# Attention sums copied unscaled by ScalarE, 1/sum moved into the moving selection, output bias carried by a row of the values' bank

## The edit

ScalarE copies the value sums of both groups out of their banks unscaled. VectorE multiplies a second selection by 1/sum as soon as it has the reciprocal, and the selection matmuls take that product as their moving operand. Row R = 8 of each bank of values is filled once with the output bias; its scores are zero, so its sum of exps is PC = 154, and the new selection holds 154 in that row. The tanh has no bias any more.

```diff
--- before.py
+++ after.py
@@ -42,7 +42,8 @@
 
 C_ID = 0
 C_SEL = C_ID + 128
-C_SEL2 = C_SEL + NB
+C_OUT = C_SEL + NB
+C_SEL2 = C_OUT + NB
 C_FOLD = C_SEL2 + NB
 C_MASK = C_FOLD + B
 C_OWN = C_MASK + 2
@@ -63,7 +64,10 @@
         for half in range(2):
             row = 32 * (pair // NP) + 2 * (pair % NP) + half
             c[row, C_SEL + half * NC + pair] = 1
+            c[row, C_OUT + half * NC + pair] = 1
             c[row, C_SEL2 + 2 * pair + half] = 1
+
+    c[R, C_OUT:C_OUT + NB] = PC
     for r in range(128):
         c[r, C_FOLD + r % B] = 1.0 / T
     c[32:, C_MASK + 0] = -1
@@ -94,6 +98,7 @@
         cst = sb("cst", [128, C_ALL], F32)
         ident = cst[:, C_ID:C_ID + 128]
         sel = cst[:, C_SEL:C_SEL + NB]
+        sel_out = cst[:, C_OUT:C_OUT + NB]
         sel2 = cst[:, C_SEL2:C_SEL2 + NB]
         fold = cst[:, C_FOLD:C_FOLD + B]
         big = cst[:, C_BIG:C_BIG + PC]
@@ -124,7 +129,7 @@
         b3 = sb("b3", [128, J, 4, 32], BF16)
         ones = sb("ones", [128, 128], BF16)
         onesf = sb("onesf", [B, 128], F32)
-        bo = sb("bo", [128, 1], F32)
+        bo = sb("bo", [128, 128], F32)
         ew = sb("ew", [128, E, 128], F32)
         eb = sb("eb", [128, E], F32)
         gw = sb("gw", [128, E], F32)
@@ -142,6 +147,8 @@
         masked = [sb(f"masked{g}", [128, PC], F32) for g in range(G)]
         den = [sb(f"den{g}", [128, 1], F32) for g in range(G)]
         rden = [sb(f"rden{g}", [128, 1], F32) for g in range(G)]
+
+        share = [sb(f"share{g}", [128, NB], F32) for g in range(G)]
 
         aw = [sb(f"aw{g}", [128, PAD + 2 * NB], F32) for g in range(G)]
         vs = [sb(f"vs{g}", [128, 128], F32) for g in range(G)]
@@ -224,10 +231,11 @@
         s_ex = sem("exp_ready")
         s_dn = sem("exp_summed")
         s_rd = sem("rden_ready")
+        s_sh = sem("shares_ready")
         s_eT = sem("exp_transposed")
         s_a = sem("weights_placed")
         s_vl = sem("values_ready")
-        s_vs = [sem(f"values_scaled{g}") for g in range(G)]
+        s_vs = sem("values_copied_out")
         s_aT = sem("attn_transposed")
         s_at = sem("attn_ready")
         s_xa = sem("xa_loaded")
@@ -344,9 +352,10 @@
 
         @block.gpsimd
         def _(pool):
+            pool.memset(bo[:, :], 0.0).then_inc(s_pm, 1)
             pool.memset(mhalf[:, :], -0.5).then_inc(s_pm, 1)
             pool.memset(zsum[:, :], 0.0).then_inc(s_zs, 1)
-            pool.wait_ge(s_pm, 1)
+            pool.wait_ge(s_pm, 2)
 
             def pack_tails(g):
                 for n in range(2):
@@ -413,7 +422,8 @@
             act.dma_start(xa[:, :], x_tb[0:128, :]).then_inc(s_xa, 16)
             act.dma_start(bi[:, :, :], b_ih).then_inc(s_bw, 16)
             act.dma_start(bh[:, :, :], b_hh).then_inc(s_bw, 16)
-            act.dma_start(bo[:, :], b_out).then_inc(s_bw, 16)
+            act.wait_ge(s_pm, 1)
+            act.dma_start(bo[R:R + 1, :], b_out.rearrange("h one -> one h")).then_inc(s_bw, 16)
             act.dma_start(wf[:, :, :], w_gates).then_inc(s_w, 16)
 
             def copy_xT(n):
@@ -475,15 +485,13 @@
                 act.wait_ge(s_c, k + 1)
                 act.activation(tc[g][:, :], c2[g], ACT.Tanh, scale=0.5).then_inc(s_tc, 1)
 
-            def scale_values(t):
-
-                act.wait_ge(s_vl, 2 * t + 1)
-                act.wait_ge(s_rd, 2 * t + 1)
-                act.activation(vs[0][:, :], ps_val[0], ACT.Copy, scale=rden[0][:, 0:1]).then_inc(s_vs[0], 1)
+            def copy_values(k, g):
+                act.wait_ge(s_vl, k + 1)
+                act.copy(vs[g][:, :], ps_val[g]).then_inc(s_vs, 1)
 
             def attn(k, t, g):
                 act.wait_ge(s_aT, k + 1)
-                act.activation(attn_all[:, t, g * NB:(g + 1) * NB], ps_atT[g], ACT.Tanh, bias=bo[:, 0:1])\
+                act.activation(attn_all[:, t, g * NB:(g + 1) * NB], ps_atT[g], ACT.Tanh)\
                     .then_inc(s_at, 1)
 
             act.wait_ge(s_bw, 48)
@@ -510,8 +518,9 @@
                     copy_x_rows(n + 2)
                 if t % 2 == 1 and n + 3 < STEPS2:
                     copy_xT(n + 3)
-                scale_values(t)
+                copy_values(2 * t, 0)
                 attn(2 * t, t, 0)
+                copy_values(2 * t + 1, 1)
             attn(TURNS - 1, T - 1, 1)
             store_z(STEPS2 - 2)
             store_z(STEPS2 - 1)
@@ -604,6 +613,11 @@
             ln1_stats(3)
             ln1_mean_var(3)
 
+
+            for g in range(G):
+                dve.memset(ps_row[g], 0.0).then_inc(s_ms, 1)
+                dve.tensor_copy(ps_val[g], bo[:, :]).then_inc(s_ms, 1)
+
             def row_max(k, g):
                 dve.wait_ge(s_sc, k + 1)
 
@@ -633,14 +647,11 @@
                 dve.wait_ge(s_ex, k + 1)
                 dve.tensor_reduce(den[g][:, :], expo[g][:, :], AX_X, ALU.add).then_inc(s_dn, 1)
 
-            def one_over_sum(k, g):
+            def shares(k, g):
                 dve.wait_ge(s_dn, k + 1)
                 dve.reciprocal(rden[g][:, :], den[g][:, :]).then_inc(s_rd, 1)
-
-            def scale_values(k, g):
-                dve.wait_ge(s_vl, k + 1)
                 dve.wait_ge(s_rd, k + 1)
-                dve.tensor_scalar(vs[g][:, :], ps_val[g], rden[g][:, 0:1], None, ALU.mult).then_inc(s_vs[g], 1)
+                dve.tensor_scalar(share[g][:, :], sel_out, rden[g][:, 0:1], None, ALU.mult).then_inc(s_sh, 1)
 
             def ln2_add(n):
                 dve.wait_ge(s_yT, n + 1)
@@ -666,8 +677,6 @@
             for t in range(T):
                 n = t // 2
                 ka, kb = 2 * t, 2 * t + 1
-                if t >= 1:
-                    scale_values(kb - 2, 1)
                 for g in range(G):
                     c_terms(2 * t + g, g)
                     h_out(2 * t + g, g)
@@ -682,16 +691,15 @@
                 if t % 2 == 1 and n + 4 < STEPS2:
                     ln1_stats(n + 4)
                     ln1_mean_var(n + 4)
-                one_over_sum(ka, 0)
+                shares(ka, 0)
                 place_weights(kb, 1)
                 sum_exp(kb, 1)
-                one_over_sum(kb, 1)
+                shares(kb, 1)
                 if t % 2 == 0 and n >= 2:
                     ln2_apply(n - 2)
                 if t % 2 == 1 and n >= 1:
                     ln2_stats(n - 1)
                     ln2_mean_var(n - 1)
-            scale_values(TURNS - 1, 1)
             ln2_apply(STEPS2 - 2)
             ln2_add(STEPS2 - 1)
             ln2_stats(STEPS2 - 1)
@@ -889,9 +897,10 @@
                 return last
 
             def transpose_attn(k, g):
-                pe.wait_ge(s_vs[g], k // G + 1)
+                pe.wait_ge(s_vs, k + 1)
+                pe.wait_ge(s_sh, k + 1)
                 for q in range(J):
-                    last = mm(ps_atT[g][quadrant(q), :], vs[g][:, quadrant(q)], sel, start=False, stop=True,
+                    last = mm(ps_atT[g][quadrant(q), :], vs[g][:, quadrant(q)], share[g][:, :], start=False, stop=True,
                               skip_group_check=True)
                 last.then_inc(s_aT, 1)
 
@@ -913,6 +922,7 @@
             for g in range(G):
                 open_gates(g)
             pe.wait_ge(s_vc, 10)
+            pe.wait_ge(s_ms, 3 * G + 1)
 
             for t in range(T):
                 n = t // 2
```

## The program it belongs to

```python
def step(carry, x_t):                                  # 128 steps, each needs the last
    h, c, attn = carry
    gates = concat([x_t, attn]) @ W_ih.T + b_ih + h @ W_hh.T + b_hh
    i, f, g, o = split(gates, 4)
    c = sigmoid(f) * c + sigmoid(i) * tanh(g)
    h = sigmoid(o) * tanh(c)
    alpha = softmax(einsum('bc,bsc->bs', h @ Wq.T, context))   # 77 positions
    ctx = einsum('bs,bsc->bc', alpha, context)
    attn = tanh(concat([ctx, h]) @ Wout.T + b_out)
    return (h, c, attn), attn

x = x + scan(step, layernorm(x))          # x: 64 x 128 x 128
x = x + mixture_of_experts(layernorm(x))  # top 2 of 8 experts, gelu, averaged gating
```

## The kernel as it stood

| | |
|---|---|
| median of 3 runs | 1180.73 us (1180.47 to 1182.45) |
| profiled execution | 1184.74 us, span 1182.9 us |
| TensorE matmul busy | 1125.5 us (95%) |
| VectorE busy | 726.3 us (61%) |
| ScalarE busy | 571.2 us (48%) |
| GpSimd busy | 237.7 us (20%) |
| chain that ended last | TensorE 78%, VectorE 10%, ScalarE 6%, issue 3% |

### One profiled run, no edit

The page is one execution under the profiler, slowest core; times in us unless marked ns, Lnnn a source line. Parts: engine busy times, 40 slices in busy tenths (PEclk is TensorE's granted clock), DMA queues, the critical chain, the costliest instruction groups (busy, mean ns, idle before and its releaser), DMA issues.

```text
span 1182.9 us, 71453 instructions
## 1 busy us (share of the span) xinstructions
PE 1125.5 (95%) x31806; PEld 761.2 (64%) x31806; DVE 726.3 (61%) x3351; ACT 571.2 (48%) x1869; POOL 237.7 (20%) x584
## 2 busy tenths in 40 slices
PE   5999999999999999999999999999999999979998
PEld 2666666666766676667666666666666666644443
DVE  4455555655555555555555555555555555549998
ACT  1344444444444444444444444444444444439887
POOL 1011111111111111111011111111111111019997
PEclk9999999999999999999999999999999999989999
DMA  5211111111111111111111111111111111001222
GB/s 231 61 49 48 42 44 49 39 48 49 48 48 47 40 48 38 49 49 49 46 44 48 44 38 49 48 49 49 47 43 45 47 39 47 26 22 50 76 72 72
DMA packets 71524, 61.47 MB, mean 52 GB/s; under 512 B 8368, under 2 KB 57776, under 8 KB 70704
## 3 DMA queue, kind: packets, MB, share of 16 engines
q1 hardware_dynamic: 70496, 55.47, 14.7%
q10 hardware_dynamic: 720, 1.44, 0.3%
HBM read 35.91 MB, written 20.97 MB: 48 GB/s over the span
## 4 chain that ended last, share of the span: by engine, by line
PE 78%; DVE 10%; ACT 6%; issue 3%; POOL 0%; POOLq 0%
PE bank L886 17%; PE bank L861 16%; PE bank L984 9%; PE bank L879 7%; PE bank L842 7%; PE bank L849 5%; PE bank L787 5%; PE bank L894 3%; PE bank L869 3%; DVE aw L623 3%; ACT expo L456 2%; PE bank L785 2%; PE bank L872 2%; DVE masked L610 2%; ACT tg L463 2%
## 5 line engine op out<-in xcount | busy, mean ns | idle before, releaser
L861 PE MATMUL bank<-keys,hT 128*8 128x154 f32 (+3 forms) x8192 | 325.8, 295 | 10.2 <-DVE hT L630 3.3
L886 PE MATMUL bank<-vals,aw 128*8 128x128 f32 (+3 forms) x8192 | 309.5, 272 | 2.0 <-issue 1.9
L861 PEld LDWEIGHTS bank<-keys,hT 128*8 128x8 f32 (+3 forms) x8192 | 186.8, 89 | 102.7 <-DVE hT L630 45.2
L456 ACT ACTIVATE expo<-masked,neg_max 128x154 f32<-128x154 f32 x256 | 108.7, 425 | 225.2 <-DVE neg_max L610 225.2
L886 PEld LDWEIGHTS bank<-vals,aw 128*8 128x8 f32 (+3 forms) x8192 | 206.2, 88 | 6.1 <-issue 4.1
L463 ACT ACTIVATE tg<-bank 128x128 f32<-128x128 f32 x256 | 70.9, 277 | 112.9 <-PE bank L842 112.8
L371 POOL TENSOR_TENSOR zsum<-zsum,z 128x128 f32<-128x128 f32 x64 | 29.2, 456 | 444.9 <-DVE z L663 444.9
L634 DVE TENSOR_REDUCE den<-expo 128x1 f32<-128x154 f32 x256 | 79.1, 309 | 63.0 <-ACT expo L456 63.0
L486 ACT ACTIVATE ctx_attn<-bank,bo 128x32 f32<-128x32 f32 x256 | 73.6, 287 | 85.5 <-PE bank L894 84.9
L984 PE MATMUL bank<-zT,ew 128*128 128x512 f32 x256 | 114.8, 602 | 0.0
L842 PE MATMUL bank<-wg,ctx_attn 128*32 128x128 f32 x2032 | 109.5, 279 | 4.2 <-ACT ctx_attn L486 0.8
(11 more groups left out here) (106 smaller groups left out, 1750.0 us busy)
## 6 DMA issues: line engine op xcount, KB each, us to landing
x_gate_rows<-x_rows SPq DMA_DIRECT2D x64, 256.0 KB, 2.8
x_gates<-x_gate_rows SPq DMA_DIRECT2D x256, 64.0 KB, 2.1
ctx_attn<-in_ctx_dup SPq DMA_DIRECT2D x4, 1024.0 KB, 12.1
xb<-in_x_tbd SPq DMA_DIRECT2D x64, 64.0 KB, 2.1
xo<-in_x_tbd SPq DMA_DIRECT2D x16, 256.0 KB, 2.7
out<-res SPq DMA_DIRECT2D x16, 256.0 KB, 2.0
xa<-in_x_tbd SPq DMA_DIRECT2D x63, 64.0 KB, 2.0
wf<-in_w_gates ACTq DMA_DIRECT2D x1, 832.0 KB, 12.3
```

The costliest lines, as they stand in the source:

```text
L456: act.activation(expo[g][:, :], masked[g][:, :], ACT.Exp, bias=neg_max[g][:, 0:1], scale=-1.0).then_inc(s_ex, 1)
L861: last = mm(ps_row[g][rows_of(j, width), :], pair_of(hT[g], j * NP + i, i), keys[:, g * J * NP + j * NP + i, :], start=(i == NP - 1), stop ...
L886: last = mm(ps_val[g][rows_of(j, width), :], pair_of(aw[g], j * NP + i, i), vals[:, g * J * NP + j * NP + i, :], start=False, stop=(i == 0 ...
```

## Forecast, written ahead of the run

The recurrence, 128 turns of about 7.5 us with in-order TensorE as spine, was taken to bound the kernel. 0.10 us less 0.01 to 0.03 us, times 127 turns, gave 9 to 12 us: 1170 us, range 1163 to 1178 us.

## On the chip

Faster: a run takes 0.53% less time than it did.

The changed kernel takes 1173.89 us (median of 5 runs, 1173.53 to 1175.76) against 1180.47 us for the kernel before (5 runs). The ratio is 0.9947, 95% interval 0.9933 to 0.9962: 6.6 us are gained.

The account below looks back on a forecast made before the run.

Parts of the forecast that it names:

- the place: Where group 1's value sums leave their bank: ScalarE copy (246 ns) for VectorE scaling (351 ns), chain 0.10 us shorter.
- times 127 turns: Group 1's saving of 0.10 us less 0.01 to 0.03 us, counted for 127 turns: 9 to 12 us.
- a delay of 0.01 to 0.03 us: On ScalarE, group 1's copy may hold up group 0's next gate tanh; first allowed as 0.00 to 0.03 us.
- some slack: Group 0's chain at its gate tanh was said to have spare time when the copy delays it; no size given.
- Group 0's copy: ScalarE's scaling of group 0 falls from 367 to 246 ns while TensorE streams value matmuls: nothing to 0.03 us.
- The added work: Two 128x32 products a turn on VectorE, 192 ns each, behind the reciprocals: about 0.24 us against 0.30 us idle.

## Afterwards

### Why the prediction was right, and which term was too large

**The main cause.** The gain comes from group 1's value sums leaving their bank by a ScalarE copy of 267 ns instead of a VectorE scaling of 351 ns, in those turns in which TensorE is the chain from there on. In the even turns, which also hold the matmuls of the x rows, the selection matmuls start 0.09 us sooner and all of TensorE's later work moves up: the median even turn went from 8.04 to 7.95 us, the median odd turn stayed at 7.54 us. 63 times 0.09 us is 5.7 of the 6.6 us measured (1180.47 to 1173.89 us). With the old scaling put back ahead of the even turns only, these turns were 8.04 us again and the ratio to the kernel before went from 0.9947 to 0.9981; put back ahead of the odd turns only, it was 0.9957, and no median turn changed.

**The step on the place and its size: right.** The prediction took 0.10 us from a ScalarE copy of the same shape (246 ns) and VectorE's 351 ns. The copy took 267 ns; from its start to the selection matmuls it was 0.32 us instead of 0.41 us.

**The step that failed: times 127 turns.** The prediction read the place in one odd turn and counted its gain, 0.10 us less a delay of 0.01 to 0.03 us, for every turn (this makes 8.9 to 11.4 us, which it wrote as 9 to 12). In that very kind of turn it is worth nothing. There group 0's chain, from the gate tanh through h, scores and maximum to exp, ends last: from that tanh to that exp the median odd turn took 3.22 us before and after (the even one 3.71 and 3.62 us). Read in one odd turn of each kernel and counted from the start of the scaling or copy, the transposes of group 0's exp load after 3.91 us before and after, though group 1's scores load 0.19 us earlier. The prediction gave group 0 "some slack", to absorb a delay; it did not ask whether group 0 would hold the turn once group 1 was quicker. So about half of the expected 9 to 12 us never came; what group 1 saved in the odd turns, the shorter tanh included, became TensorE's waits for h, 3.3 us in 13 places before and 12.0 us in 61 after. The time of 1173.89 us lies inside the range, 3.9 us above the 1170 us forecast; the range of 1163 to 1178 us holds gains from about 3 to 18 us, and so it holds the gain of half the turns as well as that of all.

**Not counted: the tanh without a bias.** It fell from 287 to 198 ns, twice a turn. The Trainium skill, "ScalarE: Activation LUTs", in "What ACT_TABLE_LOAD costs", says that each operand of one value per partition adds about 93 ns to an activation; this trace agrees, with 89 ns here, and 100 ns between the scaling with 1/sum and the plain copy (367 and 267 ns). Yet it bought nothing: with a bias operand given back to the tanh (289 ns) the ratio was 0.9942, and with the bias row and the shorter tanh alone, 0.9993 with an interval over 1. In even turns the tanh lies under 0.6 us of matmuls for the x rows; in odd turns group 1's tanh is on the chain of its group, which is the shorter one.

**Group 0's copy: nothing, as counted.** With group 0 scaled by 1/sum again (369 ns) the ratio was 0.9945.

**The added work: free, as counted, though each product costs 246 ns instead of 192.** In the odd turns read, the placing of the weights starts 0.45 us after the first weight load of the transposes that feed it, in both kernels (606.85 to 607.30 before, 597.93 to 598.38 after). The product (598.12 to 598.38) ends just as the placing starts, so nothing of that idle time is left. And group 0's gate tanh was not held up by the copy put ahead of it on ScalarE, the delay that the prediction allowed for: its median start is 0.22 us after the start of the scaling or copy, in both kinds of turn, before and after. In the turn shown it starts at 608.23, 0.05 us before the copy ends (608.01 and 0.27 us).

**What stays open.** With the old scaling ahead of the even turns 0.19% of the time was still gained, while the medians of both kinds of turn were those of before. The bias row alone gave 0.07%, not clear of zero. Group 0's first exp starts at 43.20 to 44.15 us in the profiles of the six kernels that have the bias row, the changed one among them (43.31), and at 44.55 us in the one profile of before; and some single turns are longer than their kind, by up to 0.84 us before and 0.57 us after. Which of the two holds the last one or two microseconds was not separated. Nor was the product taken out by itself: that it costs nothing is read from the turns above.

TensorE's busy share was 95% before and after, while the time fell by 0.5%. The Trainium skill, "Perfetto Trace Analysis", in "Identifying the Most-Contended Engine", says that the matmul busy share is not a good measure of how close a kernel is to its limit. This trace agrees: at 95% there were still 6.6 us to gain, and the selection matmuls of an even turn, counted as busy in both, went from 0.24 to 0.16 us of the chain.

### What to carry to other kernels

A time read in one turn is worth its number of turns only if the same chain ends last in all of them; read one turn of every kind (here those with and without the x rows) before multiplying. Where two interleaved chains meet at an in-order engine, shortening one pays only up to the other; measure from one common event how far behind the other one is. Moving a per-row factor from a large operand out of a bank to a small one that is ready earlier is cheap where the engine that forms it is waiting anyway (here 0.25 us of work where the engine had been idle for 0.30 us).

### What the runs showed of the hardware

Some turns are longer than their kind. The longest even turn of the kernel before, 0.84 us over the median, has TensorE idle for 0.58 us up to 387.44 in the middle of a run of value matmuls, and the profile shows nothing that it waited for ("issue"). In that profile 21 even turns were over 0.05 us above their median, 7.5 us in all, against 17 and 4.8 us after the change. The long turns come back at nearly even distances, at other places before than after: turns 56, 68, 80, 92 and 104 before and 62, 75, 88, 101 and 114 after are among them. Why is open. So spans of single profiles are compared here only through medians of turns.

The shape of a copy does not fix its price. In the kernel after, ScalarE copies of 128x128 f32 values from a bank took 267 ns on average where they take the value sums out, and 247 and 381 ns at two other places (groups by shape, 200 to 1000 us; count | busy us, mean ns | idle):

```profile
L435 ACT COPY zT<-bank 128x128 f32<-128x128 f32 x51 | 19.4, 381 | 0.0
L431 ACT COPY xT<-bank 128x128 f32<-128x128 f32 x51 | 12.6, 247 | 0.0
```

The prediction had sized its copy by the cheapest of the three. The cause of the difference stays open.
